# A one-layer transformer on one core: key weights folded into the query side, VectorE normalises, the front reordered

## What was changed

There is no key product any more. With q = Wq x + bq and k = Wk y + bk, the score is x'(Wq' Wk)y + (bq' Wk)y + (x' Wq')bk + bq'bk. So the query product uses the matrix Wq'Wk (one small product in the front) and the vector Wk'bq as its bias, and the turned normalised tokens `xt`, in the tile in which they lie for the query and value products too, stand in as keys. The two last terms are constant along a row of scores; two columns more in the value product (width 66 in place of 64, the second of them is used) give the constant `cq` for each query. It is not added to the scores. The row maximum becomes `top = max + cq` (`row_top`), and `nmax = cq - top` (`row_max`); the softmax is otherwise as before.

The products of a score block were `q_split` (high and low part of the queries in the two halves of the rows) with `k_hi` and with `k_lo`; now they are `q_hi` and `q_lo` with `xt`, and the splitting of the queries works on 128 rows instead of 64.

The layer norm of the front applies mean and scale on VectorE in one instruction to a tile, where ScalarE did so from a scale and a shift; ScalarE takes the square root straight from the variance, with epsilon as its bias. The last chunk is handled as two pieces of two tiles. The bias table is copied by ScalarE alone, in another order of pieces, and the first score blocks wait for the pieces that they read, and not for the whole table. The first eight score blocks alternate between query tiles 0 and 1 and are all issued ahead of the loop; the loop runs 15 slots behind the scores where it ran 14. Query chunks 2 and 3 are made in slots 1 and 5 of the loop, where they were made before its slot 0; all value chunks are made before the loop.

The diff, cut to its core (left out are tile and semaphore declarations, the split of the list of gathers by piece, renumbered columns of the weights and biases, a changed layout of the inputs, and, in the lists of calls and in `bias_piece` and `turn_x`, the removed lines, which stand in the kernel before):

```diff
 RSQRT_MAGIC = 1597463007.0
+PIECES = [(0, 4), (4, 4), (8, 4), (12, 2), (14, 2)]
+PIECES_TO = [1, 2, 3, 5]
...
                 [79, 80, 81, 83]]
-EARLY = 3
-LATE_QV = [4, 6, 5, 8]
-LAG = 14
+SCORE_ORDER = [(0, 0), (1, 0), (0, 1), (1, 1), (0, 2), (1, 2), (0, 3), (1, 3)]
+SCORE_ORDER += [(t, b) for t in range(2, NT) for b in range(4)]
+SCORE_AT = {tb: n for n, tb in enumerate(SCORE_ORDER)}
+EARLY = 8
+LATE_Q = {1: 2, 5: 3}
+LATE_V = {}
...
-EXP_AT = [7, 9, 10, 11]
+EXP_AT = [8, 9, 10, 11]
...
+        bias_bank = [ps_s[:, 0, :], ps_s[:, 1, :], ps_f[:, 1, :], ps_s[:, 0, :], ps_s[:, 1, :]] + [ps_f[:, 1, :]] * 3
+        def x_bank(i):
+            return ps_f[:, 0, :] if i % 2 else ps_t[:, 0, :]
         def q_bank(c):
-            return ps_t[:, 2, :] if c % 2 else ps_o[:, :]
+            return (ps_o[:, :], ps_t[:, 2, :], ps_f[:, 0, :], ps_f[:, 1, :])[c]
...
+                if c == 0:
+                    pool.wait_ge(wt_ready, 1)
+                nc.gpsimd.tensor_scalar(cq[:, tiles], v[:, tiles, D + 1], bq_bk[:, 0:1], D ** -0.5, ALU.add, ALU.mult
...
+            def std(i):
+                t0, n = PIECES[i]
+                if i == 0:
+                    act.wait_ge(eps_ready, 1)
+                act.wait_ge(mv1_ready, i + 1)
+                nc.scalar.activation(std1[:, t0:t0 + n], mv1[:, t0:t0 + n, 1], ACT.Sqrt, bias=eps[:, 0:1]
+                                     ).then_inc(std1_ready, 1)
+            def x_hi(i):
+                t0, n = PIECES[i]
+                act.wait_ge(xn1_done, i + 1)
+                nc.scalar.activation(xn1_split[:, t0:t0 + n, 0:D], xn1[:, t0:t0 + n, :], ACT.Copy).then_inc(xn1_hi_ready, 1)
+            def copy_xt(i):
+                t0, n = PIECES[i]
+                act.wait_ge(xt_turned, i + 1)
+                nc.scalar.activation(xt[:, t0 * P:(t0 + n) * P], x_bank(i)[:, 0:n * P], ACT.Copy).then_inc(xt_ready, 1)
...
+            bias_piece(0)
             std(0)
             bias_piece(1)
             x_hi(0)
+            bias_piece(2)
+            bias_piece(3)
+            copy_xt(0)
             std(1)
+            copy_q(0)
             x_hi(1)
+            bias_piece(4)
+            copy_xt(1)
+            copy_v(0)
             std(2)
+            x_hi(2)
+            copy_v(1)
+            std(3)
+            copy_xt(2)
+            std(4)
+            x_hi(3)
+            x_hi(4)
+            copy_q(1)
+            copy_xt(3)
+            copy_xt(4)
+            load_exp()
             bias_piece(5)
+            copy_v(2)
+            copy_v(3)
+            bias_piece(6)
             bias_piece(7)
...
-                nc.tensor.transpose(ps_t[:, 0, r * D:(r + 1) * D], w_nat[:, 2 * D * r:2 * D * (r + 1)], ident[0:D, 0:D])
...
+            nc.tensor.matmul(ps_t[:, 0, WQ], wq_nat, wk_nat, start=True, stop=True)
+            nc.tensor.matmul(ps_t[:, 0, 3 * D:3 * D + 2], wq_nat, b_qk_s[:, 0:2], start=True, stop=True)
+            nc.tensor.matmul(ps_t[:, 0, WC + NB:WC + NB + 1], wk_nat, b_qk_s[:, 0:1], start=True, stop=True)
+            nc.tensor.matmul(ps_t[:, 0, WC + NB + 1:WC + NB + 2], b_qk_s[:, 0:1].to_broadcast([D, P]), b_qk_s[:, 1:2],
+                             start=True, stop=True)
+            nc.tensor.transpose(ps_t[:, 0, 2 * D:3 * D], w_nat[:, 4 * D:6 * D], ident[0:D, 0:D])
+            nc.tensor.transpose(ps_t[:, 0, WR], rw_nat[:, :], ident[0:E, 0:E])
...
+            def bias_piece(n):
+                if n >= 3:
+                    pe.wait_ge(*bias_done(n - 3 if n <= 5 else n - 1))
+                nc.tensor.matmul(bias_bank[n][:, 0:bias_width(n)], row_part[:, :],
+                                 col_part[:, bias_cols(n)], start=True, stop=True).then_inc(biasmm, 1)
+            def turn_x(i):
+                t0, n = PIECES[i]
+                pe.wait_ge(xn1_ready, i + 1)
+                if i == 0:
                     pe.wait_ge(wt_ready, 1)
+                elif i >= 2:
+                    pe.wait_ge(xt_ready, i - 1)
+                for t in range(n):
+                    mm = nc.tensor.transpose(x_bank(i)[:, t * P:(t + 1) * P], xn1_split[:, t0 + t, :].bitcast(F32), ident)
                 mm.then_inc(xt_turned, 1)
...
             def make_q(c):
                 cols = slice(c * 512, (c + 1) * 512)
-                pe.wait_ge(xt_ready, c + 1)
-                if c >= 2:
-                    pe.wait_ge(q_ready, c - 1)
+                pe.wait_ge(xt_ready, PIECES_TO[c])
+                if c == 2:
+                    pe.wait_ge(xt_ready, NPC)
+                if c == 3:
+                    pe.wait_ge(*bias_done(7))
                 nc.tensor.matmul(q_bank(c), w_hi[:, WQ], xt[:, cols], start=True, stop=False)
                 nc.tensor.matmul(q_bank(c), w_lo[:, WQ], xt[:, cols], start=False, stop=True).then_inc(q_mm, 1)
...
-                t, b = u // 4, u % 4
+                t, b = SCORE_ORDER[u]
                 if u == 0:
                     pe.wait_ge(q_ready, 1)
-                    pe.wait_ge(bias_act, len(BW) // 2)
-                    pe.wait_ge(bias_dve, (len(BW) + 1) // 2)
+                if u < NB_S:
+                    pe.wait_ge(*bias_done((3, 4)[u]))
                 if t == 0:
-                    pe.wait_ge(k_ready, b + 1)
+                    pe.wait_ge(*bias_done(b + 1))
+                elif t % 4 == 0 and b == 0:
+                    pe.wait_ge(*bias_done(4 + t // 4))
+                if t == 0:
+                    pe.wait_ge(xt_ready, PIECES_TO[b])
                 if t > 0 and t % CH == 0 and b == 0:
                     pe.wait_ge(q_ready, t // CH + 1)
                 if u >= NB_S:
                     pe.wait_ge(s_read, u - NB_S + 1)
-                queries = q_split[:, t * P:(t + 1) * P]
-                keys = slice(b * 512, (b + 1) * 512)
-                nc.tensor.matmul(ps_s[:, u % NB_S, :], queries, k_hi[:, keys], start=True, stop=False)
-                nc.tensor.matmul(ps_s[:, u % NB_S, :], queries, k_lo[:, keys], start=False, stop=True).then_inc(s_mm, 1)
+                keys = xt[:, b * 512:(b + 1) * 512]
+                nc.tensor.matmul(ps_s[:, u % NB_S, :], q_hi[:, t * P:(t + 1) * P], keys, start=True, stop=False)
+                nc.tensor.matmul(ps_s[:, u % NB_S, :], q_lo[:, t * P:(t + 1) * P], keys, start=False, stop=True).then_inc(s_mm, 1)
...
-                if k == 0:
+                if k == 1:
                     pe.wait_ge(v_copied, NC)
-                    pe.wait_ge(q_ready, NC)
+                if k == 2:
+                    pe.wait_ge(q_ready, 2)
                 for b in range(2):
                     for t in range(2):
                         mm = nc.tensor.transpose(ps_t[:, k % NB_T, (2 * b + t) * P:(2 * b + t + 1) * P],
...
                     mm.then_inc(out_turned, 1)
                     last_read[stage_bank[g, j]] = (res_done, g + 1)
+            bias_piece(0)
+            bias_piece(1)
+            bias_piece(2)
+            bias_piece(3)
+            bias_piece(4)
             turn_x(0)
+            make_q(0)
+            make_v(0)
+            scores(0)
+            turn_x(1)
+            scores(1)
+            make_v(1)
+            scores(2)
             bias_piece(5)
+            turn_x(2)
+            scores(3)
+            make_q(1)
+            scores(4)
+            turn_x(3)
+            turn_x(4)
+            scores(5)
+            scores(6)
+            scores(7)
+            make_v(2)
+            make_v(3)
             bias_piece(6)
             bias_piece(7)
             for k in slots:
+                if k in LATE_V:
+                    make_v(LATE_V[k])
+                if k in LATE_Q:
...
+            def chunk_var(i):
+                t0, n = PIECES[i]
+                dve.wait_ge(mv1_ready, i + 1)
+                nc.vector.tensor_scalar(var1[:, t0:t0 + n], mv1[:, t0:t0 + n, 1], EPS, None, ALU.add).then_inc(var1_ready, 1)
...
+            def chunk_newton(i):
+                t0, n = PIECES[i]
+                near = near1[:, t0:t0 + n]
+                dve.wait_ge(rs_step, i + 1)
+                dve.wait_ge(var1_ready, i + 1)
+                then_own(newton_1(nr[:, 0, 0:n], near, var1[:, t0:t0 + n]))
+                then_own(newton_2(nr[:, 1, 0:n], nr[:, 0, 0:n], near))
+                newton_3(rstd1[:, t0:t0 + n], nr[:, 1, 0:n], near).then_inc(rstd1_ready, 1)
+            def normalise(i):
+                t0, n = PIECES[i]
+                dve.wait_ge(rstd1_ready, i + 1)
+                for t in range(t0, t0 + n):
+                    ins = nc.vector.tensor_scalar(xn1[:, t, :], h0[:, t, :], mv1[:, t, 0:1], rstd1[:, t:t + 1],
+                                                  ALU.subtract, ALU.mult)
+                ins.then_inc(xn1_done, 1)
+            def x_lo(i):
+                t0, n = PIECES[i]
+                dve.wait_ge(xn1_hi_ready, i + 1)
+                nc.vector.tensor_tensor(xn1_split[:, t0:t0 + n, D:2 * D], xn1[:, t0:t0 + n, :],
```

(88 more changed lines are left out.)

266 lines of the change are left out of this document (83 added, 183 removed).

## The program it belongs to

```python
h = W[x] + positions                                   # 2048 x 64

xn = (h - mean) / sqrt(var + 1e-5)
Q = xn @ Wq.T + bq ; K = xn @ Wk.T + bk ; V = xn @ Wv.T + bv
attn = Q @ K.T / sqrt(64)
bias = sum(beta[n] * cos(2 * pi * abs(i - j) / T[n]))   # T = 24, 720
h = h + softmax(attn + bias) @ V

xf = layernorm(h)
e = argmax(xf @ router_w.T + router_b)                 # one of 32
r = relu(relu(xf @ W1[e] + b1[e]) @ W2[e] + b2[e])     # 64 -> 16 -> 64
out = h + r
```

## Baseline

| | before |
|---|---|
| time, median of 3 runs | 173.11 us (172.94 to 173.94) |
| time of the profiled execution | 173.86 us |
| its span on the core | 172.0 us |
| TensorE matmul busy | 147.9 us (86%), 964 instructions |
| TensorE weight load busy | 127.6 us (74%) |
| VectorE busy | 132.8 us (77%), 449 instructions |
| ScalarE busy | 119.7 us (70%), 238 instructions |
| GpSimd busy | 63.4 us (37%), 144 instructions |
| granted TensorE clock | full in all 40 slices |
| chain that ended last | TensorE 61%, VectorE 10%, GpSimd 9%, ScalarE 8%, issue 8%, DMA 2% |

### Profiler output for the unedited kernel

One profiled execution on the slowest core, in us unless ns is written; L12 is line 12 of the kernel. 1 busy time (PEld: TensorE's weight loads), 2 busy tenths in 40 slices (PEclk: granted clock), 3 DMA queues, 4 the chain that ended last, 5 costly groups with the idle time before them and its releaser, 6 DMA issues.

```text
span 172.0 us, 3125 instructions
## 1 busy us (share of the span) xinstructions
PE 147.9 (86%) x964; PEld 127.6 (74%) x964; DVE 132.8 (77%) x449; ACT 119.7 (70%) x238; POOL 63.4 (37%) x144
## 2 busy tenths in 40 slices
PE   0262758899779999999999999999999989889894
PEld 0131326686369999999999999899999879767694
DVE  0396487589999999999999999778798746878610
ACT  2014695776759689687696697699879799568240
POOL 5777720066930000560732712772670025300000
PEclk9999999999999999999999999999999999999999
DMA  5811430000000000000000000000000000000001
GB/s 114 163 23 23 93 85 0 0 2 4 0 0 0 0 6 0 2 0 4 0 0 2 0 4 2 0 4 0 2 0 4 31 0 4 0 0 32 2 4 61
DMA packets 2793, 2.88 MB, mean 17 GB/s; under 512 B 1041, under 2 KB 2183, under 8 KB 2760
## 3 DMA queue, kind: packets, MB, share of 16 engines
q1 hardware_dynamic: 1960, 1.66, 3.9%
q0 software_dynamic: 544, 0.78, 2.3%
q10 hardware_dynamic: 272, 0.23, 0.7%
HBM read 2.14 MB, written 0.52 MB: 16 GB/s over the span
## 4 chain that ended last, share of the span: by engine, by line
PE 61%; DVE 10%; POOL 9%; ACT 8%; issue 8%; DMA 2%; DVEq 0%; ACTq 0%
PE ps_t L725 13%; POOL h L382 9%; PE ps_s L710 9%; PE ps_s L711 8%; PE ps_o L738 7%; PE ps_o L740 7%; ACT col_or_prt L556 2%; DVE sc L977 2%; ACT pr L549 2%; DMA h<-in_tok_w,idx 1%; DVE pmax L1038 1%; PE ps_f L825 1%; PE ps_f L754 1%; PE ps_f L826 1%; PE ps_s L816 1%
## 5 line engine op out<-in xcount | busy, mean ns | idle before, releaser
L1049 DVE TENSOR_TENSOR col_or_prt<-ps_t,col_or_prt 128x512 fp32r<-128x512 f32 x64 | 44.0, 688 | 8.3 <-ACT col_or_prt L556 8.2
L556 ACT ACTIVATE col_or_prt<-ps_t 128x512 fp32r<-128x512 f32 x64 | 37.4, 607 | 10.5 <-PE ps_t L725 10.0
L977 DVE CUSTOM_DVE_ANT_0 sc<-ps_s,bias 128x512 f32<-128x512 f32 x64 | 43.1, 680 | 1.5 <-PE ps_s L711 1.4
L725 PE MATMUL ps_t<-ident_rev,pr 128*128 128x128 f32 x256 | 38.5, 273 | 0.0
L549 ACT ACTIVATE pr<-sc,nmax 128x1024 f32<-128x1024 f32 x32 | 37.1, 1160 | 0.0
L738 PE MATMUL ps_o<-col_or_prt,v_split 128*128 128x256 f32 x128 | 34.3, 290 | 0.1
L740 PE MATMUL ps_o<-col_or_prt,v_split 128*128 128x256 f32 x128 | 33.0, 281 | 0.0
L710 PE MATMUL ps_s<-k_hi,q_split 128*128 128x512 f32 x64 | 31.1, 486 | 2.2 <-DVE pmax L977 2.2
L725 PEld LDWEIGHTS ps_t<-ident_rev,pr 128*128 128x128 f32 x256 | 29.9, 142 | 1.5
L738 PEld LDWEIGHTS ps_o<-col_or_prt,v_split 128*128 128x128 f32 x128 | 24.1, 188 | 2.4 <-DVE col_or_prt L1049 0.3
L711 PE MATMUL ps_s<-k_lo,q_split 128*128 128x512 f32 x64 | 25.6, 400 | 0.0
(11 more groups left out here) (207 smaller groups left out, 292.4 us busy)
## 6 DMA issues: line engine op xcount, KB each, us to landing
pos_or_res<-in_c_pos SPq DMA_DIRECT2D x1, 384.0 KB, 5.3
out<-pos_or_res SPq DMA_DIRECT2D x3, 128.0 KB, 1.9
h<-in_tok_w,idx POOLq DMA_INDIRECT x16, 2.5
w_nat<-in_w_d SPq DMA_DIRECT2D x1, 256.0 KB
col_or_prt<-in_c_col POOLq DMA_DIRECT2D x1, 248.0 KB, 5.5
mask_f<-in_c_mask SPq DMA_DIRECT2D x1, 130.0 KB
pos_or_res<-in_c_pos SPq DMA_DIRECT2D x1, 128.0 KB, 4.8
w_s<-in_w_h SPq DMA_DIRECT2D x1, 128.0 KB
```

The lines of the kernel that those rows point to most:

```text
L556: nc.scalar.activation(prt_hi[:, k % 4, :], ps_t[:, k % NB_T, :], ACT.Copy).then_inc(p_hi, 1)
L725: mm = nc.tensor.transpose(ps_t[:, k % NB_T, (2 * b + t) * P:(2 * b + t + 1) * P], pr[:, (2 * m + t) % 4, (2 * q + b) * P:(2 * q + b + 1) ...
L977: nc.vector.tensor_tensor_reduce(sc[:, t % 2, b * 512:(b + 1) * 512], ps_s[:, u % NB_S, :], bias[:, b0:b0 + 512], 1.0, -3.0e38, ALU.add, A ...
L1049: nc.vector.tensor_tensor(prt_lo[:, k % 4, :], ps_t[:, k % NB_T, :], prt_hi[:, k % 4, :].bitcast(F32), ALU.subtract).then_inc(p_lo, 1)
```

## On the chip

The edit cost 4.5% of the run time.

The changed kernel takes 180.62 us (median of 4 executions, 180.08 to 182.71) against 173.25 us; the ratio is 1.0447 (95% interval 1.04 to 1.0494), 7.4 us slower.

What follows compares the result with a forecast made beforehand. Bounds: the front until the first keys, then a steady loop with VectorE and TensorE both full. Sum: 173.1 - 6 (earlier opening) + 1.3 (query work) + 2 (row maxima) = 170.4, less 0.6 (score lead): 169.8 us, range 166.8 to 172.6.

Steps and rivals of the forecast that it cites:

- would open near 44 us: Loop opening: first exponential 3.1 us earlier, some 3 us more from less waiting; 50.00 becomes near 44, a gain of 6.
- the loop would give back 2.7 us: Inside the loop: 1.3 us lost to query work, 2 to row maxima, 0.6 regained by one score step more ahead.
- The last token piece is turned near 30 us and the first row maximum is ready near 33: Front: VectorE's work counted behind the token landing at 24.55 us gives these times, with key products, copies and splits gone.
- ScalarE's list delays the first exponential: Front: table load of 1.28 us and bias and value copies put the first exponential at 37.3 us, 3.1 earlier than before.
- Less waiting between the exponentials and the loop gives 3 us more: Between first exponential and loop opening: less waiting, some 3 us gained, so the loop opens near 44 us.
- The second step of a row maximum costs near 2 us in the loop: Loop, VectorE: one more dependent step of some 0.24 us per row maximum; twelve cost near 2 us after slack.
- The query splits in the loop cost 1.3 us: Loop: two query products and two splits of 0.76 us move into it, costing about 1.3 us on VectorE.
- One score step more ahead of the loop is worth 0.6 us: Score lead: one more score step running ahead of the loop gains 0.6 us, taking the forecast from 170.4 to 169.8 us.
- The rival: Front and loop: scattered waits return exponentials to 40 us, fuller VectorE loses 3.5 us and more: 175 us; slower chance 0.08.

Runs made afterwards that it cites:

- a kernel in which full rate came by 34.1 us: The changed kernel with value chunks 2, 3 and bias pieces 6, 7 moved behind the first exponential and the one-step row maximum: 173.64 us, ratio to before 1.0009.
- the changed kernel with its lists mended: The changed kernel with value chunks 2 and 3 and bias pieces 6 and 7 moved between the exponentials: 175.63 us, ratio to before 1.014.
- the other pair: The changed kernel with value chunks and bias pieces moved behind the first exponential, with the two-step row maximum (175.63 us) and with the one-step one (173.64 us).

## Review

### Why the prediction was wrong

The main cause of the slower time is the order of work ahead of the first exponential. Two value chunks and two bias pieces, each pair through one PSUM bank, stood in the lists of TensorE and ScalarE between the first row maximum (38.1 us) and the first exponential (42.78 us; before 40.44). With these four moved behind it and nothing else, the kernel took 175.63 us instead of 180.62, and the first exponential started at 37.5 us. Two smaller causes follow. The second dependent step of each row maximum costs 2.0 us: with it taken away too, the kernel took 173.64 us, ratio to before 1.0009. The loop's offset of 15 slots in place of 14, with the exponentials' slots that go with it, costs 1.8 us net: with 14 slots and TensorE kept busy in its pauses it took 171.86 us, ratio to before 0.993. These three are 8.8 us of 180.62; undone, they turn a kernel 7.4 us slower than before into one 0.7% faster.

The forecast was 169.8 us: the loop, which the first subtraction of turned probabilities opens, would open near 44 us in place of 50.00, and the loop would give back 2.7 us. It opened at 51.62, 7.6 us behind the forecast, and gave back 5.1. Of the 7.6 us, 5.1 are the first row maximum, 0.4 ScalarE's list behind it, and 2.1 the way from the first exponential to the opening.

Point by point:

- **The last token piece is turned near 30 us and the first row maximum is ready near 33.** Wrong, and the step that carries most of the miss: they came at 34.7 and 38.1 us, and the row maximum of the kernel before had come at 38.46. The forecast said that both kernels wait for the last tokens, which land at 24.55 us in the kernel before, and counted VectorE's work from there. The changed kernel did not wait: VectorE was some 4.2 us behind and added the last positions at 28.74 us. Part of the rest is TensorE: its products of 512 columns started 0.43 us apart until 37.6 us, and 0.23 apart at full rate. In a kernel in which full rate came by 34.1 us, and the row maximum was one step, it was ready at 37.0. That VectorE's backlog is the reason is read from its timeline. With the normalisation taken off VectorE alone the tokens were turned no earlier, so no run shows it. (The forecast also counts three key splits behind the landing before; there are four.)
- **ScalarE's list delays the first exponential.** Right in mechanism and size: 4.3 us had been put between the row maximum and the exponential, and 4.7 were measured. The forecast saw the wait and took it as part of the new kernel; as the other terms stood, it still left a gain. Without it the row maximum was late but the kernel 5.0 us faster, which shows it as the largest single cost.
- **Less waiting between the exponentials and the loop gives 3 us more.** Wrong. From the first exponential to the opening it took 8.8 us, before 9.6, so 0.7 less. TensorE's pauses ahead of it were followed by nearly 7 us at half clock. With 11 idle products to fill the pauses and nothing else the clock stayed full there and the kernel took 179.13 us, 1.5 less, of which 0.6 was already there at VectorE's first addition. With the four pieces of work moved between the exponentials it took 9.6 us, as before, though the clock did not fall. So the half clock is not all that kept the 3 us away; the other part stays open.
- **The second step of a row maximum costs near 2 us in the loop.** Right in size: 2.0 us in the changed kernel with its lists mended, and 2.1 us (175.56 against 173.49) when the two steps were put into the kernel before. In the kernel before the loss lay inside the loop, as forecast. In the other pair 1.2 of 1.8 us had been gained by the opening, and the clock's rise, 2.4 us earlier there, may have a part in it.
- **The query splits in the loop cost 1.3 us.** Right in size, as far as two traces tell, and only a transfer: made ahead of the loop they took 1.5 us from its first slots, opened it 1.6 us later and made the kernel 0.9 us slower (174.54 us). The kernel before made the same splits in its front, while it waited for other things.
- **One score step more ahead of the loop is worth 0.6 us.** Wrong in sign. From the seventh subtraction of turned probabilities on, the kernel takes 114.1 us to the end before the change and 117.1 after it; 116.3 with the one-step maximum, and 114.2 with 14 slots as well. So the offset and the slots of the exponentials, which were only changed together, cost 2.0 us there, and about 1.1 are paid back by a better start with 15 slots. The sum put nothing for this. The offset also changes which of VectorE's small operations share a slot.
- **The rival: the scattered waits put the exponentials back to 40 us and the fuller loop loses 3.5 us, 175 us.** This is what happened, only stronger: exponentials from 42.8 us, and 5.1 us lost from the opening of the loop to the end (6.7 less 1.6). A chance of 0.08 was too low for a sum whose largest term came from a count of work behind one landing.

With the three costs undone, and five idle products put in, the kernel is 0.7% faster than before; how much of that is the folding of the key weights, no run tells. The normalisation on VectorE is not a cause: put back on ScalarE alone it gave 181.25 us. Left open are the opening, which comes 1.6 us later with 14 slots than with 15, whether the offset or the exponentials' slots count, and which of the operations that now share a slot matter most; that VectorE's crowded slot holds TensorE up is inferred from the timelines and not shown by a run of its own.

### What to carry to other kernels

When work is taken off the chain behind a landing, first ask whether the engine that does the rest is free at the landing; its backlog counts beside the list of what is left. In a software pipeline in which two engines are full, treat the slot offset as a cost of its own: count each engine's work slot by slot, not the average, and compare offsets from one slot on, not from one block on. Look for copies that hand one bank to and fro ahead of the first instruction that opens the pipeline; moving them behind it was worth 5.0 us here. And a test of a change of half a per cent should look at the granted clock of each stretch before its time is believed.

### What the runs showed of the hardware that was not expected

- The granted clock fell behind short pauses: TensorE was busy 1.43 and 1.31 us in two windows of 2 us, its two waits for ScalarE there lasted 0.57 and 0.69 us, and 0.50 was granted from 41.3 to 48 us. Later pauses of the same sort (1.26 and 1.43 us busy in the windows from 156 to 160 us) left it at 1.00 in the changed kernel's profiled execution. In the kernel with nothing but the one-step maximum they did not (0.50 from 159 to 166 us, and a mean of 0.944 to 0.951 in all four executions). Its work came 1.0 us earlier there and its last stretch took 2.8 us longer; that the shift is the reason is not shown.
- A granted clock of 1.00 ahead of its first fall did not mean full rate. Products of 512 columns started 0.43 us apart until some 32 us in the kernel before and until 37.6 us in the changed one, 0.23 us apart in the loop, and 0.43 again where 0.50 was granted.
- 5 idle products, in the pauses of the kernel with 14 slots, went with the clock staying at 1.00 from 40 to 60 us, and with 3.2 us less (171.86 against 175.05).
- A VectorE step on one number per row that depends on the step ahead costs more than its duration of 0.16 us: 0.38 us from the start of the two steps to the next instruction, against 0.13 for the one step of before.

```profile
58.76 0.26 DVE L1040 TENSOR_SCALAR top<-pmax,cq 128x1 f32<-128x1 f32 x1
59.06 0.16 DVE L1046 TENSOR_TENSOR nmax<-cq,top 128x1 f32<-128x1 f32 x1
59.14 0.74 DVE L1001 SCALAR_TENSOR_TENSOR q_lo<-ps_f,b_col,q_hi 128x512 fp32r<-128x512 f32 x1
```

The Trainium skill (VectorE: DVE Perf Modes, the section on the TRN2 errata) says that operations from SBUF pay a fixed latency for each instruction, between instructions; these rows fit it, with 0.26 us for a first step on two numbers per row and 0.30 from its start to the second. They cannot tell the latency from the wait for the first step's result; the third instruction, which waits for neither, starts 0.08 us behind the second.
